# Moving a context chunk's square, split, turns and loads within the eight steps of an attention loop

## The diff under test

The sum of squares of the next chunk moves, on ScalarE, from behind the exponentials of step 0 to the head of step 0 (not in the first chunk). The high cast of the next context (ScalarE) moves from the end of step 2 to the head of step 3, and the low part (GpSimd) from step 2 to step 3. The two context turns move from step 2 to either side of the high turn of step 4, and the raw load from step 3, ahead of its low turn, to step 4, behind its low turn. The three early expert weights, which were issued in steps 0, 1 and 2 of chunk 1, are issued in step 7 of chunks 0, 1 and 2; Wo and b_out go from chunk 0 to step 7 of chunk 3, and proj to step 7 of chunk 4. No arithmetic is changed.

```diff
--- before.py
+++ after.py
@@ -40,6 +40,7 @@
 KEYS_AHEAD = 2
 WEIGH = 2
 SCALES = 9
+SPLIT_AT = 3
 VW = DH + 2
 VS = HD + 2
 NE = 16
@@ -390,23 +391,24 @@
             for i in range(NC):
                 for k in range(HP):
                     t = i * HP + k
+                    if i + 1 < NC and k == SPLIT_AT + 1:
+                        turn_ctx(i + 1, 0)
                     turn_hi(t)
-                    if i + 1 < NC and k == 2:
-                        turn_ctx(i + 1, 0)
+                    if i + 1 < NC and k == SPLIT_AT + 1:
                         turn_ctx(i + 1, 1)
-                    if i + 2 < NC and k == 3:
+                    turn_lo(t)
+                    if i + 2 < NC and k == SPLIT_AT + 1:
                         sp.dma_start(raw, ctx_chunks[i + 2]).then_inc(raw_loaded, 16)
-                    turn_lo(t)
-                    if i == 0 and k == 5:
+                    if i < PREFETCHED and k == 7:
+                        load_unit(sp, i)
+                    if i == PREFETCHED and k == 7:
                         sp.dma_start(Wo_sb[:, :, :], Wo.rearrange("(j p) d -> p j d", p=P)).then_inc(s_rest, 16)
                         sp.dma_start(b_sb[:, :], b_out.rearrange("(a d) -> a d", a=1)).then_inc(s_rest, 16)
-                    if i == 0 and k == 6:
+                    if i == PREFETCHED + 1 and k == 7:
                         sp.wait_ge(bd_zero, 1)
                         for h in range(H):
                             r = h % 8 * HD
                             sp.dma_start(bd[r:r + HD, h // 8, h % 8 * F:(h % 8 + 1) * F], proj[h]).then_inc(s_rest, 16)
-                    if i == 1 and k < PREFETCHED:
-                        load_unit(sp, k)
 
             sp.wait_ge(s_ready, T_ALL)
             for n in range(EARLY_UNITS, KEY_UNITS):
@@ -462,7 +464,7 @@
                                        ).then_inc(fall_ready, 1)
                     if k == 1 and not last:
                         pool.tensor_scalar(raw, raw, ctx_scale, None, ALU.mult).then_inc(scaled, 1)
-                    if k == 2 and not last:
+                    if k == SPLIT_AT and not last:
                         pool.wait_ge(ctxhi_ready, i + 2)
                         pool.tensor_tensor(ctx_part[1].rearrange("p (k j n) -> p j k n", k=KH, j=CT),
                                            raw.rearrange("p j (k n) -> p j k n", k=KH),
@@ -554,12 +556,16 @@
             def block_(i, par, first=False, last=False):
                 for k in range(HP):
                     keys = not (last and k >= HP - KEYS_AHEAD)
+                    if k == 0 and not first and not last:
+                        square(i + 1)
+                    if k == SPLIT_AT and not last:
+                        split_ctx(i + 1)
                     if keys and not (first and k == 0):
                         for half in range(2):
                             take_keys(i, k, half)
                     exps(i, k, par, 0)
                     exps(i, k, par, 1)
-                    if k == 0 and not last:
+                    if k == 0 and first:
                         square(i + 1)
                     if first and k == 0:
                         for n, (half, j) in enumerate(FIRST_VALUES):
@@ -570,8 +576,6 @@
                         for n, (ahead, half, j) in enumerate(VALUES[k]):
                             if not (last and ahead):
                                 take_values(unit_no(i, k, 2 + n), ring_bank(k, 2 + n), half, j)
-                    if k == 2 and not last:
-                        split_ctx(i + 1)
                     if last and k >= HP - KEYS_AHEAD:
                         for n in ((0, 1, 2), (3, 4))[k - HP + KEYS_AHEAD]:
                             act.wait_ge(wT_ps, n + 1)
```

## What the kernel has to compute

```python
# x: 1 x 128 x 256, context: 1 x 12544 x 256; 16 heads of 64
q = (x @ Wq).reshape(B, L, H, DH).transpose(0, 2, 1, 3)
k = (context @ Wk).reshape(B, R, H, DH).transpose(0, 2, 1, 3)
v = (context @ Wv).reshape(B, R, H, DH).transpose(0, 2, 1, 3)
scores = jnp.einsum('bhld,bhrd->bhlr', q, k) * SCALE
attn = jax.nn.softmax(scores, axis=-1)
out = jnp.einsum('bhlr,bhrd->bhld', attn, v)
out = out.transpose(0, 2, 1, 3).reshape(B, L, INNER)
return out @ Wo
...
x = x + xattn(layernorm(x), context)
x = x + linear_attention(layernorm(x))      # W_qkv, proj, W_out, b_out
x = x + top1_experts(layernorm(x))          # gate_w, w1, w2
```

## The kernel as it stood

| what | before |
|---|---|
| time, median of 3 runs | 1036.11 us (1035.71 to 1037.54) |
| profiled execution: its own time | 1036.36 us |
| profiled execution: span of the profile | 1034.6 us |
| TensorE matmul busy | 910.4 us (88%) |
| ScalarE busy | 713.8 us (69%) |
| VectorE busy | 632.4 us (61%) |
| GpSimd busy | 575.4 us (56%) |
| granted TensorE clock, mean | 0.958 |
| main DMA queue, share of 16 engines | 76.8% |

### Its profile

The page is one execution under the profiler, slowest core; times in us unless marked ns, Lnnn a source line. Parts: engine busy times, 40 slices in busy tenths (PEclk is TensorE's granted clock), DMA queues, the critical chain, the costliest instruction groups (busy, mean ns, idle before and its releaser), DMA issues.

```text
span 1034.6 us, 24473 instructions
## 1 busy us (share of the span) xinstructions
PE 910.4 (88%) x9246; PEld 512.3 (50%) x9246; DVE 632.4 (61%) x1331; ACT 713.8 (69%) x973; POOL 575.4 (56%) x378
## 2 busy tenths in 40 slices
PE   4699979989999899999999999999999999657685
PEld 3255545555455455545555554555545555346332
DVE  6666646766667666666666666676666767413241
ACT  4687847877787787877868778787878887704131
POOL 3185753946749576674857658485674855510000
PEclk9899989999999999999999999999999999958598
DMA  8089896895968959696885968879596878994197
GB/s 274 19 156 192 175 236 108 152 171 92 217 116 176 149 112 196 110 202 108 157 161 110 211 110 183 138 136 174 104 202 120 157 135 134 209 331 155 41 368 247
DMA packets 497345, 169.14 MB, mean 163 GB/s; under 512 B 460881, under 2 KB 492386, under 8 KB 497250
## 3 DMA queue, kind: packets, MB, share of 16 engines
q1 hardware_dynamic: 495890, 162.45, 76.8%
q10 hardware_dynamic: 1360, 5.24, 1.3%
HBM read 51.92 MB, written 0.13 MB: 50 GB/s over the span
## 4 chain that ended last, share of the span: by engine, by line
PE 30%; issue 18%; DMA 13%; POOL 12%; ACT 9%; SPq 9%; DVE 7%; ACTq 0%; DVEq 0%; POOLq 0%
PE pair L941 30%; DMA late_mem<-Pall 10%; POOL Pall L473 10%; ACT late_mem L550 5%; SPq L373 3%; SPq L378 2%; ACT Vall L516 2%; DMA late_mem<-in_L_ffn_w_dram 1%; DVE pair L780 1%; DVE pair L777 1%; DMA bd<-in_L_ffn_w_dram 1%; SPq L398 1%; SPq L348 1%; SPq L407 1%; SPq L367 1%
## 5 line engine op out<-in xcount | busy, mean ns | idle before, releaser
L473 POOL TENSOR_TENSOR Pall<-late_mem,Pall 128x1792 f16<-128x1792 f32 x112 | 401.9, 3588 | 282.9 <-ACT alpha L586 145.8
L941 PE MATMUL pair<-late_mem 128*128 128x448 f16 (+1 forms) x2520 | 528.6, 366 | 10.1 <-DVE late_mem L720 9.9
L941 PEld LDWEIGHTS pair<-late_mem 128*128 128x128 f16 x2520 | 238.8, 98 | 283.4 <-issue 32.5
L731 DVE SCALAR_TENSOR_TENSOR Vall<-pair,Vall 128x512 f16<-128x512 f32 x196 | 129.0, 687 | 207.9 <-ACT Vall L516 207.9
L550 ACT ACTIVATE late_mem<-pair,negmax,columns 128x896 f32<-128x896 f32 x224 | 233.1, 1095 | 11.5 <-DVE negmax L785 11.5
L511 ACT ACTIVATE late_mem<-pair 128x448 f16<-128x448 f32 x222 | 120.6, 543 | 162.2 <-PE pair L941 160.9
L941 PE MATMUL pair<-Vall,late_mem 128*128 128x65 f16 (+1 forms) x4704 | 164.8, 195 | 52.7 <-DMA late_mem<-Pall 39.2
L941 PEld LDWEIGHTS pair<-Vall,late_mem 128*128 128x128 f16 x4704 | 157.9, 99 | 88.0 <-issue 71.4
L584 ACT CAST Pall<-late_mem 128x1792 f16<-128x1792 f32 x112 | 191.2, 1707 | 0.0
L941 PE MATMUL pair<-late_mem,qT 64*128 64x448 f16 x1344 | 148.2, 354 | 20.2 <-ACT late_mem L550 13.4
L777 DVE TENSOR_REDUCE pair<-pair 128x1 f32<-128x896 f32 x112 | 123.0, 1098 | 60.3 <-PE pair L941 60.2
(11 more groups left out here) (158 smaller groups left out, 403.2 us busy)
## 6 DMA issues: line engine op xcount, KB each, us to landing
late_mem<-in_L_ffn_w_dram SPq DMA_DIRECT2D x15, 1024.0 KB, 11.0
late_mem<-in_ctx_dram SPq DMA_DIRECT2D x14, 896.0 KB, 6.5
early<-in_L_ffn_w_dram SPq DMA_DIRECT2D x6, 1024.0 KB, 6.7
late_mem<-in_L_ffn_w_dram ACTq DMA_DIRECT2D x5, 1024.0 KB, 10.2
late_mem<-Pall SPq DMA_TRANSPOSE x224, 4.2
Wo_sb<-in_L_ffn_w_dram SPq DMA_DIRECT2D x2, 1024.0 KB, 8.2
bd<-in_L_ffn_w_dram SPq DMA_DIRECT2D x2, 1024.0 KB, 7.8
early<-in_L_xattn_Wk_dram SPq DMA_DIRECT2D x1, 1024.0 KB, 7.5
```

The lines of the kernel that those rows point to most:

```text
L473: pool.tensor_tensor(P_part[b][1], P32[b], P_part[b][0], ALU.subtract).then_inc(plo_ready, 1)
L731: v.scalar_tensor_tensor(value_at(V_lo, half, j, DH), projected(at), KV_SCALE, value_at(V_hi, half, j, DH), ALU.mult, ALU.subtract).then_i ...
L941: return pe.matmul(out_, lhsT, rhs, start=start, stop=stop, skip_group_check=True)
```

## Forecast, written ahead of the run

The prediction took TensorE to bound the loop over chunks, with time lost only where it waits. Its terms summed as 1036 - 11 - 22 - 3 + 10, about 1010 us; it predicted 1011 us, range 995 to 1031.

## Timing with the edit

Change in run time: -2.4%.

The changed kernel took 1012.58 us (median of 4 runs, 1007.48 to 1015.94) against 1036.82 us before: a ratio of 0.9755, 95% interval 0.9725 to 0.9785, so 24.2 us less. The profiled execution after is the longest of its four (1015.94 us, span 1014.2 us), so the two traces differ by only 20.4 us.

What follows compares the result with a forecast made beforehand.

Steps and rivals of the forecast that it cites:

- Load and split: Step 3's low turn, with split later and raw load behind step 4's low turn, spares step 5's 1.84 us wait: 22 us.
- The square at the head of step 0: On ScalarE, mostly hidden in idle time before the key casts; step 2's 0.88 us waits for exponentials go: about 11 us.
- The early weights: Three weight loads no longer in consecutive steps of chunk 1: 3 us, guessed from the longest wait, 4.7 us.
- The late split: In step 3 the 1.71 us split delays key casts; TensorE may wait for a ring bank: 0.8 us a chunk, 10 us.
- The rival: Split costs 1.71 us in 13 chunks, 1.84 us wait moves to step 7, first term lost: about 1050 us; slower 0.10.

## Review

### Why the prediction was right, and where it was not

The time was forecast well (1011 us against 1012.58 us), and the largest gain was found. The closeness of the sum is partly luck: the term for the weights was too small by 4 us, those for load and square were too large by 4 us together, and the cost, of nearly the right size, arose in another step and by another wait than was said.

**The main cause: the raw chunk's load no longer stands in front of a low turn.** In each of chunks 0 to 11, a raw context load of 896 KB was issued directly ahead of the low turn of step 3; that turn held its queue for 5.16 us and the weighted sum of step 5 waited 1.84 us in the chunk that was read. The load of that chunk in the kernel before:

```profile
515.37 1.01 SPq L398 DMA_DIRECT2D late_mem<-in_ctx_dram  x1
```

Moving this one issue behind step 4's low turn, with all else as before, took the kernel from 1037.61 to 1018.12 us, and step 5 from 7.74 to 6.34 us. Putting it ahead of that low turn in the changed kernel brought the time from 1012.58 back to 1033.76 us. The Trainium skill, page DMA: Bandwidth & Descriptors, section Queues, rings and completion order, says that each DMA engine takes the descriptors of one ring in ring order. The rows agree: in the kernel before, the turn issued next after the load holds its queue for 4.2 to 5.5 us in all 12 chunks, and of the other turns of weights in the loop half take about 1.5 us and nine in ten less than 2.7 us.

**Load and split, said to bring 22 us together.** The size was near, for 19.5 us was measured, but the load alone brought all of it. The prediction had named the split's place on GpSimd as part of the cause; with the split left in step 2 step 5 was as short. The 1.84 us that was multiplied by 12 is the longest of these waits in chunks 2 to 11, and step 5 gained 1.40 us on average; chunk 1 fell by another 4.2 us. Nor does every undisturbed step take 7.47 us: steps 1 and 5 have one value unit, and step 5 takes 6.34 us when nothing waits.

**The square at the head of step 0, said to bring 11 us.** Right: alone it brought 9.7 us, and the waits of step 2's scores for exponentials disappeared. Step 0 became 1.15 us shorter and step 1 0.33 us longer: the square hides for the most part in the time in which ScalarE waits for the first keys.

**The early weights, said to bring 3 us.** Mis-sized: alone, spread over three chunks (with Wo, b_out and proj moved as well), they brought 7.0 us. The step read only the longest wait, 4.7 us. Chunk 1 had 9.7 us of waits for turned weights, and 2.7 us with the loads spread. Behind the waits TensorE also ran at a lower clock, a second price that the prediction left out; chunk 1 became 8.1 us shorter in all, and chunk 0, which now has a load, 1.1 us longer. The windows of the kernel before show the clock: the rows from 138.90 and from 151.50 us stand directly behind waits of 3.04 and 4.71 us, with a granted clock (the third number from the end) of 0.53 and 0.52, near the lower of its two levels (1.2 of 2.4 GHz), and the last row, which starts some 5 us later, is back at 1.00.

```profile
core 0: us, PE busy (x) PEld busy (x) DVE busy (x) ACT busy (x) POOL busy (x), PEclk, DMA share, GB/s
136.00:138.00 2.00, 0.00 (x0) 0.00 (x0) 1.29 (x2) 2.00 (x3) 0.00 (x0) 1.00 1.16 228
138.90:141.50 2.60, 2.52 (x44) 2.39 (x46) 0.06 (x1) 0.00 (x0) 2.60 (x1) 0.53 0.91 280
...
151.50:156.30 4.80, 4.72 (x55) 3.07 (x56) 0.41 (x2) 0.00 (x0) 3.92 (x2) 0.52 0.92 184
156.30:160.00 3.70, 3.70 (x21) 1.85 (x20) 3.54 (x6) 1.79 (x3) 0.19 (x1) 1.00 1.04 193
```

**The late split, said to cost 10 us through a ring bank in step 3.** The sign was right and the size was near (13.2 us is what putting the split and its turns back into step 2 gained, at 999.37 us), but this is the step whose mechanism failed, so that the size came near by luck. The ring wait is there, 0.94 us in the chunk read, yet step 3 grew by only 0.34 us, since it replaces a wait for a low turn, and step 4 became 0.3 us shorter: together they cost nothing. The cost is in step 6, where the keys of the next chunk wait for a context that is now turned in step 4: from 7.47 to 8.13 us in nine of chunks 2 to 11, and to 11.52 us in chunk 6 and 11.60 us in chunk 0 of the execution that was profiled. With the split and its turns in step 2, step 6 took 7.43 us and no matmul waited for the turned context. The prediction did not follow the context turns to their first reader. Before, they had the time from step 2 to step 6; in the change that slack is used up.

**The rival, the late split at its whole 1.71 us and the wait moved to step 7.** Neither happened. (Its terms are 22 us for 13 late splits and 3 us back for the weights, with nothing from load and square: 1055 us and not 1050.) Step 3 grew by 0.34 us only. Step 7 took 8.26 us against 8.16 before, although the high turn behind the load held its queue 4.78 us: in the chunk read, the weighted sum that needs this turn started 11.6 us after its issue, where the low turn of step 3 had been issued 7.8 us before its weighted sum, a wait of 1.84 us included.

In sum, with the experiments in place of the terms: 1036.8 - 19.5 - 9.7 - 7.0 + 13.2 = 1013.8 us, against 1012.58 us measured. The 13.2 us were taken from that same time, so the sum checks one thing, that the three gains add up: 36.2 us one by one, and 37.5 us together (999.37 us). The under-read weights (4 us) made up for part of a cost that was 3 us larger and of gains of load and square that were 4 us smaller.

### What to carry to other kernels

Look at what stands directly behind a bulk load in its DMA queue: a short transfer with a near deadline should be issued ahead of the load, and the load put where the next transfer has a step or two of slack. When preparation is moved later in a loop, follow it to its first reader and count the slack that remains; here the split's move cost nothing in its own steps and, three steps later, 0.7 us in most chunks and some 4 us in two. Price a cluster of loads by all waits in its stretch and by the granted clock behind them, not by the longest wait.

### What the runs showed of the hardware

The clock fell behind shorter waits too. In chunk 6 of the changed kernel TensorE waited 2.33 us for the turned context, and then the 24 matmuls of that step took 6.71 us instead of 5.03; the windows show a granted clock of 0.83 and 0.70 and then 1.00 again:

```profile
447.70:450.10 2.40, 0.07 (x2) 0.00 (x1) 2.37 (x5) 0.87 (x2) 1.56 (x1) 1.00 1.39 107
450.10:452.00 1.90, 1.90 (x9) 0.98 (x10) 0.26 (x2) 0.54 (x1) 1.90 (x1) 0.83 1.15 301
452.00:456.70 4.70, 4.70 (x19) 1.89 (x18) 1.31 (x3) 3.01 (x4) 0.64 (x3) 0.70 1.17 295
456.70:460.00 3.30, 3.30 (x59) 2.17 (x58) 2.32 (x5) 2.27 (x3) 0.81 (x1) 1.00 0.21 39
```

That step took 11.52 us where step 6 of the chunks on either side took 8.0 us; chunk 0 had the same, with a wait of 2.58 us, a clock of 0.60 behind it (86.5 to 90.3 us) and 11.60 us for the step. The length of the one wait does not decide it: in the changed kernel with the load put ahead of the low turn, the clock stayed at 1.00 behind a wait of 2.61 us (723.8 to 732.0 us) and was 0.57 behind one of 2.15 us (776.8 to 779.2 us).

The new wait of step 6 is thus one that can grow into a dearer one in a single chunk, and the changed kernel's times spread over 8.5 us; without that wait, in the kernel with split and turns put back, they lay within 1.8 us (998.57 to 1000.36). That the spread comes from such single chunks fits these rows but was not shown for the other executions, which have no trace here.
